# Edge gathers of 127 rows, written out, in a five-pass graph network

## The diff under test

A chunk now holds 127 edges in partitions 0 to 126. The host repeats the last edge of a chunk in partition 127, and that partition's relative destination is moved away by 1e6, so its one-hot is empty. A pass has 200 supers in 50 turns, but only 1575 chunks hold edges; GpSimd gathers these, and one chunk for each of the last three supers. Its loop is written out for all supers of all passes, and it reads indices directly from SRC or IDX3; IDXB, its copies by SyncE, and the waits for them are gone. On VectorE, far_super (windows beyond the first) moves behind the next one-hot and the node stage.

```diff
+ROWS = 127
-SUPERS = -(-E // (SUPER * SLOTS)) * SLOTS
+SUPERS = -(-E // (ROWS * GROUP * SLOTS)) * SLOTS
+FILLED = -(-E // ROWS)
@@ sync
-            for p in range(LAYERS):
-                numbers = IDX3 if p == 4 else SRC
...
-                with sp.Fori(0, TURNS) as i:
-                    for h in range(SLOTS):
-
-                        sp.wait_ge(gathered[h], slot_gathered(p, i))
-                        sp.sem_inc(sp_go, 1)
-                        sp.dma_start(IDXB[:, h, :], numbers[:, bass.ds(i * (SLOTS * GROUP) + (SLOTS + h) * GROUP, GROUP)])\
-                          .then_inc(idx_staged[h], 16)
-                        if p == 1:
-                            sp.wait_ge(pre_done, i * SLOTS + (h + 2))
...
+            with sp.Fori(0, TURNS) as i:
+                for h in range(SLOTS):
+                    sp.wait_ge(pre_done, i * SLOTS + (h + 2))
+                    sp.sem_inc(sp_go, 1)
+                    stream(i * SLOTS + (h + 2), h % 2)
@@ gpsimd
-            def gathers(p, i, h):
-
-                pool.wait_ge(idx_staged[h], i * 16 + 16 * ((TURNS + 1) * p + 1))
+            def gathers(p, s):
+
+                numbers = IDX3 if p == 4 else SRC
+                h = s % SLOTS
                 if p == 1:
-                    pool.wait_ge(mixed, i * SLOTS + (h + 1))
+                    pool.wait_ge(mixed, s + 1)
                 else:
-                    pool.wait_ge(summed, i * SLOTS + (SUPERS * p + h + 1))
-                pool.sem_inc(pool_go, 1)
-                for j in range(GROUP):
+                    pool.wait_ge(summed, SUPERS * p + s + 1)
+                filled = max(1, min(GROUP, FILLED - s * GROUP))
+                for j in range(filled):
+                    c = s * GROUP + j
                     pool.indirect_dma_start(
-                        out=G[:, h, j, 0:tabs[p].shape[1]], out_offset=None, in_=tabs[p],
-                        in_offset=bass.IndirectOffsetOnAxis(ap=IDXB[:, h, j:j + 1], axis=0),
-                    ).then_inc(gathered[h], 16)
+                        out=G[0:ROWS, h, j, 0:tabs[p].shape[1]], out_offset=None, in_=tabs[p],
+                        in_offset=bass.IndirectOffsetOnAxis(ap=numbers[0:ROWS, c:c + 1], axis=0),
+                    ).then_inc(gathered[h], 16 * (GROUP - j if j == filled - 1 else 1))
...
-                with pool.Fori(start, TURNS) as i:
-                    for h in range(SLOTS):
-                        gathers(p, i, h)
+                for s in range(SUPERS):
+                    gathers(p, s)
@@ vector
+            link(nc.vector.tensor_scalar(AWAY[:, :], PIOTA[:, :], ROWS - 0.5, NOWHERE, ALU.is_ge, ALU.mult))
+            link(nc.vector.tensor_scalar(DREL[:, 0:SUPERS, :], DREL[:, 0:SUPERS, :], AWAY[:, 0:1], None, ALU.add))
...
-                        far_super(p, i * SLOTS + h, h, m)
                         one_hot((h + 1) % 2, targets(i * SLOTS + (h + 1))).then_inc(onehot_ready, 1)
...
                         stage_of_turn(dve, turn_units, node[p], h)
+                        far_super(p, i * SLOTS + h, h, m)
```

More of the change, by code:

```diff
@@ L38 @@
 GROUP = 8
+ROWS = 127
 SUPER = GROUP * P
 SLOTS = 4
-SUPERS = -(-E // (SUPER * SLOTS)) * SLOTS
+AHEAD = SLOTS * GROUP
+SUPERS = -(-E // (ROWS * GROUP * SLOTS)) * SLOTS
 TURNS = SUPERS // SLOTS
 CHUNKS = SUPERS * GROUP
+FILLED = -(-E // ROWS)
+NOWHERE = 1e6
 UNIT = 250
@@ L53 @@
 RMAX = bass.bass_isa.ReduceOp.max
-SPANS_READY, ROWS_READY, PREP_READY, TABLES_READY = 5, 31, 33, 35
+SPANS_READY, ROWS_READY, PREP_READY, TABLES_READY = 5, 33, 35, 37
 ROWS_OUT = 4 * 16
@@ L84, in gnn_kernel @@
         INV = sb("INV", [P, 2 * UNITS])
-        SRC = sb("SRC", [P, CHUNKS + SLOTS * GROUP], I32)
-        IDX3 = sb("IDX3", [P, CHUNKS + SLOTS * GROUP], I32)
+        SRC = sb("SRC", [P, CHUNKS], I32)
+        IDX3 = sb("IDX3", [P, CHUNKS], I32)
         DREL = sb("DREL", [P, SUPERS + 1, GROUP])
@@ L93, in gnn_kernel @@
         DONE_I = sb("DONE_I", [1, TURNS + 1], I32)
-        IDXB = sb("IDXB", [P, SLOTS, GROUP], I32)
         G = sb("G", [P, SLOTS, GROUP, P])
@@ L123, in gnn_kernel @@
         PIOTA = sb("PIOTA", [P, 1])
+        AWAY = sb("AWAY", [P, 1])
         IDENT = sb("IDENT", [P, P])
@@ L200, in gnn_kernel @@
         products = sem("products")
-        idx_staged = [sem(f"idx_staged{h}") for h in range(SLOTS)]
+        first_in = sem("first_in")
         gathered = [sem(f"gathered{h}") for h in range(SLOTS)]
@@ L205, in gnn_kernel @@
         added = sem("added")
-        pool_go, act_go, dve_go = sem("pool_go"), sem("act_go"), sem("dve_go")
+        act_go, dve_go = sem("act_go"), sem("dve_go")
         pe_go, sp_go = sem("pe_go"), sem("sp_go")
@@ L248, in gnn_kernel @@
         early = [
-            (IDX3[:, 0:CHUNKS], type_c),
+            (IDX3[:, :], type_c),
             (w1[:, :], W1), (b1c[:, :], b1), (w2[:, :, :], W2.rearrange("(a p) c -> p a c", p=P)),
@@ L306, in _ @@
         def _(sp):
-            for h in range(SLOTS):
-                sp.dma_start(IDXB[:, h, :], src_c[:, h * GROUP:(h + 1) * GROUP]).then_inc(idx_staged[h], 16)
+            sp.dma_start(SRC[:, 0:AHEAD], src_c[:, 0:AHEAD]).then_inc(first_in, 16)
             sp.dma_start(DI, dst_c).then_inc(x_in, 16)
-            sp.dma_start(SRC[:, 0:CHUNKS], src_c).then_inc(src_in, 16)
+            sp.dma_start(SRC[:, AHEAD:], src_c[:, AHEAD:]).then_inc(src_in, 16)
             sp.dma_start(AGG[0:D, 0:N], xT).then_inc(loaded, 16)
@@ L343, in _ @@
             sp.reg_mov(more, 0)
-            sp.wait_ge(const_pool, 2)
-            sp.wait_ge(src_in, 16)
-            for p in range(LAYERS):
-                numbers = IDX3 if p == 4 else SRC
[L348 to L353, removed]
-                if p == 1:
[L355 to L359, removed]
-                with sp.Fori(0, TURNS) as i:
-                    for h in range(SLOTS):
-                        sp.wait_ge(gathered[h], slot_gathered(p, i))
-                        sp.sem_inc(sp_go, 1)
-                        sp.dma_start(IDXB[:, h, :], numbers[:, bass.ds(i * (SLOTS * GROUP) + (SLOTS + h) * GROUP, GROUP)])\
-                          .then_inc(idx_staged[h], 16)
-                        if p == 1:
-                            sp.wait_ge(pre_done, i * SLOTS + (h + 2))
[L369 to L373, removed]
+            sp.wait_ge(rows_out, ROWS_OUT)
+            sp.wait_ge(prep, TABLES_READY)
+            sp.wait_ge(stored[0], all_stored(0))
+            stream(0, 0)
+            stream(1, 1)
+            with sp.Fori(0, TURNS) as i:
[3 more added lines that the diff above has]
+                    stream(i * SLOTS + (h + 2), h % 2)
             sp.wait_ge(stored[4], all_stored(4))
@@ L378, in _ @@
         def _(pool):
-            nc.gpsimd.memset(SRC[:, CHUNKS:], 0).then_inc(const_pool, 1)
-            nc.gpsimd.memset(IDX3[:, CHUNKS:], 0).then_inc(const_pool, 1)
             nc.gpsimd.iota(IOTA[:, :], [[1, P]], base=0, channel_multiplier=0,
@@ L384, in _ @@
                            allow_small_or_imprecise_dtypes=True).then_inc(const_pool, 1)
-            def gathers(p, i, h):
-                pool.wait_ge(idx_staged[h], i * 16 + 16 * ((TURNS + 1) * p + 1))
+            tabs = [x, far_tab, x2_tab, h_tab, rel_tab]
+            def gathers(p, s):
+                numbers = IDX3 if p == 4 else SRC
+                h = s % SLOTS
                 if p == 1:
-                    pool.wait_ge(mixed, i * SLOTS + (h + 1))
+                    pool.wait_ge(mixed, s + 1)
                 else:
-                    pool.wait_ge(summed, i * SLOTS + (SUPERS * p + h + 1))
-                pool.sem_inc(pool_go, 1)
-                for j in range(GROUP):
+                    pool.wait_ge(summed, SUPERS * p + s + 1)
+                filled = max(1, min(GROUP, FILLED - s * GROUP))
+                for j in range(filled):
+                    c = s * GROUP + j
                     pool.indirect_dma_start(
-                        out=G[:, h, j, 0:tabs[p].shape[1]], out_offset=None, in_=tabs[p],
-                        in_offset=bass.IndirectOffsetOnAxis(ap=IDXB[:, h, j:j + 1], axis=0),
-                    ).then_inc(gathered[h], 16)
-            tabs = [x, far_tab, x2_tab, h_tab, rel_tab]
+                        out=G[0:ROWS, h, j, 0:tabs[p].shape[1]], out_offset=None, in_=tabs[p],
+                        in_offset=bass.IndirectOffsetOnAxis(ap=numbers[0:ROWS, c:c + 1], axis=0),
+                    ).then_inc(gathered[h], 16 * (GROUP - j if j == filled - 1 else 1))
+            pool.wait_ge(first_in, 16)
             for p in range(LAYERS):
@@ L408, in _ @@
                 if p == 4:
+                    pool.wait_ge(prep, TABLES_READY)
                     pool.wait_ge(stored[3], all_stored(3))
[L410 to L417, removed]
-                with pool.Fori(start, TURNS) as i:
-                    for h in range(SLOTS):
-                        gathers(p, i, h)
+                for s in range(SUPERS):
+                    gathers(p, s)
+                    if p == 0 and s == 0:
```

(22 more changed lines are left out.)

## The program it belongs to

```python
x = layernorm(x + mlp(x + segment_sum(x[src], dst)))            # pass 0
msg = relu(concat(x[src], x[dst], edge_attr) @ mW1 + mb1) @ mW2 + mb2
x = layernorm(x + mlp(concat(x, segment_sum(msg, dst))))        # pass 1
h = l2norm(mean(x[src], dst) @ Wl1 + b1 + x @ Wr1)              # pass 2
h = relu(batchnorm(h))
out = l2norm(mean(h[src], dst) @ Wl2 + b2 + h @ Wr2)            # pass 3
x = layernorm(x + l2norm(out + x))
msg = x[src] @ weight[edge_type]                                # pass 4
x = layernorm(x + segment_sum(msg, dst))
```

## Where the time went without the edit

| | before |
|---|---|
| median of three runs | 12494.06 us (12480.39 to 12505.44) |
| profiled execution, its own time | 12507.8 us |
| its span | 12505.9 us |
| GpSimd (POOL) busy | 7765.0 us, 62% |
| TensorE (PE) busy | 5054.2 us, 40% |
| VectorE (DVE) busy | 2775.6 us, 22% |
| ScalarE (ACT) busy | 1098.9 us, 9% |
| gathers | 7840, 1568 a pass |
| DMA queue of the gathers (q0) | 250880 packets, 360.16 MB, 11.5% of 16 engines |

### One profiled run, no edit

The page is one execution under the profiler, slowest core; times in us unless marked ns, Lnnn a source line. Parts: engine busy times, 40 slices in busy tenths (PEclk is TensorE's granted clock), DMA queues, the critical chain, the costliest instruction groups (busy, mean ns, idle before and its releaser), DMA issues. The chain is left out here.

```text
span 12505.9 us, 126725 instructions
## 1 busy us (share of the span) xinstructions
PE 5054.2 (40%) x23638; PEld 4124.4 (33%) x23639; DVE 2775.6 (22%) x6801; ACT 1098.9 (9%) x1845; POOL 7765.0 (62%) x7849
## 2 busy tenths in 40 slices
PE   3444444444444444433333333555555542222222
PEld 2333333343434343432222222434434432222222
DVE  2121111122222222211111112323323321111111
ACT  1111111100000000000000000111111110000000
POOL 6666666555555555556666666666666656666666
PEclk6555555566666666655555555555555555555555
DMA  2111111122222222211111111222222211111111
GB/s 60 29 28 28 28 28 28 35 64 62 62 62 64 63 61 63 61 30 25 25 25 25 25 25 30 64 64 66 65 66 65 65 45 24 24 24 24 24 24 23
DMA packets 542215, 532.95 MB, mean 43 GB/s; under 512 B 320026, under 2 KB 377412, under 8 KB 541400
## 3 DMA queue, kind: packets, MB, share of 16 engines
q0 software_dynamic: 250880, 360.16, 11.5%
q1 hardware_dynamic: 201329, 86.54, 2.8%
q10 hardware_dynamic: 89255, 80.01, 2.1%
HBM read 444.73 MB, written 77.29 MB: 42 GB/s over the span
## 5 line engine op out<-in xcount | busy, mean ns | idle before, releaser
L958 PE MATMUL PAG<-OH,G 128*64 128x96 f32 (+2 forms) x12544 | 2295.4, 370 | 2391.3 <-DVE OH L633 1023.0
L958 PEld LDWEIGHTS PAG<-OH,G 128*64 128x64 f32 (+2 forms) x12544 | 2071.4, 242 | 2633.6 <-issue 2615.9
L395 POOL DMA_INDIRECT G<-far_tab,IDXB x1568 | 1557.7, 993 | 1390.7 <-DVE HT L927 876.5
L395 POOL DMA_INDIRECT G<-h_tab,IDXB x1568 | 1589.5, 1014 | 833.2 <-issue 480.2
L395 POOL DMA_INDIRECT G<-in_x,IDXB x1568 | 1542.4, 984 | 831.4 <-issue 456.2
L395 POOL DMA_INDIRECT G<-x_tab,IDXB x1568 | 1540.8, 983 | 833.4 <-issue 522.7
L395 POOL DMA_INDIRECT G<-rel_tab,IDXB x1568 | 1532.4, 977 | 819.3 <-issue 524.4
L662 DVE TENSOR_TENSOR AGG<-AGG,PAG 64x96 f32 (+2 forms) x980 | 245.7, 251 | 4747.8 <-remote 2601.5
L633 DVE TENSOR_TENSOR OH<-IOTA,DREL 128x768 f32<-128x768 f32 x981 | 941.0, 959 | 1140.4 <-issue 1106.9
L958 PE MATMUL PH<-HT 128*128 128x128 f32 x3152 | 646.5, 354 | 1129.6 <-DVE HT L695 788.5
L958 PEld LDWEIGHTS PH<-HT 128*128 128x128 f32 x3152 | 554.0, 255 | 1254.4 <-issue 1254.0
(11 more groups left out here) (144 smaller groups left out, 4338.2 us busy)
## 6 DMA issues: line engine op xcount, KB each, us to landing
rel_tab<-STG ACTq DMA_DIRECT2D x100, 500.0 KB
HT<-dst_rows SPq DMA_DIRECT2D x198, 192.0 KB
HT<-in_efT SPq DMA_DIRECT2D x198, 128.0 KB
G<-in_x,IDXB POOLq DMA_INDIRECT x1568
G<-far_tab,IDXB POOLq DMA_INDIRECT x1568
G<-x_tab,IDXB POOLq DMA_INDIRECT x1568
G<-h_tab,IDXB POOLq DMA_INDIRECT x1568
G<-rel_tab,IDXB POOLq DMA_INDIRECT x1568
```

What stands on the lines that cost most here:

```text
L395: pool.indirect_dma_start(out=G[:, h, j, 0:tabs[p].shape[1]], out_offset=None, in_=tabs[p], in_offset=bass.IndirectOffsetOnAxis(ap=IDXB[:, ...
L958: return nc.tensor.matmul(dst, lhsT, rhs, start=start, stop=stop, skip_group_check=True)
```

## On the chip

Run time went up by 121.2%.

The changed kernel takes 27658.67 us (median of ten runs, 27650.88 to 27667.65) where the kernel before takes 12502.0 us in ten runs beside it: a ratio of 2.2122, 95% interval 2.21 to 2.2144. The forecast was 11,650 us, so it missed in direction and by a factor of 2.4.

What follows compares the result with a forecast made beforehand. GpSimd's serial gathers were taken to bound the kernel: 12,494 - 1007 (stalls) + 65 (added gathers) + 50 (nearly empty turns) = 11,600 us, put at 11,650 us for some waiting returning as waits for sums; range 10,850 to 12,650 us.

Steps and rivals of the forecast that it cites:

- took the two prices as equal: GpSimd's gathers: one of 127 rows was taken to cost the same as one of 128, about 1.3 us with issue.
- 876.5 us of waits for VectorE's mixing: GpSimd's waits in the layer that gathers from far_tab: 876.5 us belong to VectorE's mixing and stay.
- GpSimd sets the end: Whole kernel: GpSimd's gathers and idle time, 12,471 us over five layers, make up nearly the whole span.
- 1007 us of "remote" stalls: GpSimd at group boundaries in four layers: stalls read as staged-index or loop-branch waits, 1007 us together, all removed.
- The prediction's own sentence for the other side: GpSimd and VectorE stalls may share an untouched cause; stalls stay, added work gives 12,610 us; chance of slower 0.25.
- The added work: GpSimd, each layer: ten more gathers, 65 us in all, and one nearly empty turn, 50 us in all.

## Afterwards

### Why the prediction was wrong

**The main cause.** A gather of 127 rows is not the price of one of 128: GpSimd needs 2.55 us for it instead of 0.95, and its rows leave as one share (7 x 4096 + 1 x 3840 bytes, one row packet alone on its way in 88% of the time), where those of 128 leave as sixteen (16 x 2048 bytes, up to 16 at once). The kernel before with its gathers cut to 127 rows (the edges of the last partition left out) took 27362.97 us against 12236.32; the changed kernel with 128-row gathers, the 128th row counting for nothing, took 12185.34 us. The step of the prediction that failed is the one that took the two prices as equal, since "no row prices that": with no row for it, a price that enters 7890 times deserved bounds and a share of the chances. At 1.6 us each it is 12,458 us of the 15,139 us that the span grew by.

**How the rows lost their division.** The packets gave 16, 16, 4 and 1 shares for 128, 112, 124 and 127 rows, each time the largest divisor of the count up to 16; other counts were not run. With 127, whose only such divisor is 1, one share holds all rows, and the small packets read as 15 other shares of as many 4-byte pieces as that one has rows. Read so, a gather has 16 x 127 pieces instead of 16 x 8, and GpSimd's time for it grows by about 13 to 15 ns for each row of a share ((1.29 - 0.95) / 23 and (2.55 - 1.29) / 96). With 124 = 4 x 31 rows the same count gives 16 x 31 pieces and 1.29 us; with 112 = 16 x 7, 0.93 us. The rows of a share and the number of pieces grow together in all four counts, so the runs do not tell which of them costs the time. The sixteen 4-byte packets a gather are in every kernel, whatever the number of shares.

**What came on top.** With 127 rows GpSimd pauses before every eighth gather, 5131 us in all, of which 4835 us are more than ordinary issue. In return the waits at the start of a super disappear (2373 us to 302 us, which is issue alone), since TensorE and VectorE now wait for the gathers (13,394 and 8483 us, as above); among them are the 876.5 us of waits for VectorE's mixing that the prediction said would stay (with 128-row gathers 862.5 us of them did stay). 4835 less 2071 is 2764, and with 83 us less in other gaps that makes the 2681 us of added idle time.

**That GpSimd sets the end** was right, and it is what made the miss so large: the span grew by just what the gathers and the gaps between them grew by, and they are 73% and 26% of the chain that ended last.

**That 1007 us of "remote" stalls would go** was wrong too. They were read as waits for the staged index copies or for code at the loop's branch. In the changed kernel with 128-row gathers neither exists, and 892 us of such stalls remain before the first gathers of supers; against the kernel before only 51 us were gained (ratio 0.9955). The one wait left there is the one for the sums. The trace of the kernel before shows the same: each of its 253 "remote" stalls of more than 1 us ended within 0.9 us of an update of the semaphore that counts the sums, while the last recorded update from an index copy for that slot lay a median of 35 us back. By the profile's ends of matmuls, which are modelled, it was not the sum that came late but its signal. The timeline of the changed kernel with 128-row gathers, in its last pass, shows a case:

```profile
11088.32 2.82 PE L945 MATMUL PAG<-OH,G 128*64 128x96 f32 x16
...
11106.35 0.25 DVE L649 TENSOR_TENSOR AGG<-AGG,PAG 64x96 f32 x1 [17.94 <-issue]
...
11108.45 0.97 DVE L619 TENSOR_TENSOR OH<-IOTA,DREL 128x768 f32<-128x768 f32 x1 [1.85 <-issue]
...
11109.73 2.82 PE L945 MATMUL PAG<-OH,G 128*64 128x96 f32 x16 [18.58 <-issue]
11114.37 0.94 POOL L381 DMA_INDIRECT G<-rel_tab,IDX  x1 [4.99 <-remote]
```

The gather of the last line begins a super and waits for the sum of the super four back. With the sums counted in order, that is the sum of the first line, which ended at 11091.14, and not the one just before the gather. But the sums' semaphore has no update on record between 11083.11 and 11114.11, and the gather went on 0.26 us after that. Of the 280 such stalls of over 1 us in this kernel, 278 ended more than 2 us after the sum that they needed, a median of 15 us over all. VectorE's 17.94 us are of the same stretch: its sequencer, which the busy time leaves out, worked through 15 register, load and branch instructions there, and eleven of them took 0.69 to 0.71 us each. The prediction's own sentence for the other side, that GpSimd and VectorE hang on a shared cause which the change leaves alone, described this part rightly. What delays the signals and slows the sequencer is named by no row, and stays open.

**The added work**, ten gathers and one nearly empty turn a pass, estimated at 115 us, was not measured alone. It cost less than the rest of the change gave back: the kernel that has all of it and gathers 128 rows is 51 us faster than the kernel before.

### What to carry to other kernels

Before an indirect gather is given another number of partitions, factor that number: 128 and 112 rows went out as 16 shares, 124 as 4, 127 as 1, and the price on GpSimd was 0.95, 0.93, 1.29 and 2.55 us. If a row is to count for nothing, gather it all the same and make it count for nothing in the one-hot. A cost that no row of the trace prices, and that the kernel pays thousands of times on the path that sets the end, needs a bound before it is set to zero.

### What the runs showed of the hardware that was not expected

The shares without rows are not empty. With 127 rows, packets of 64 and 60 bytes add 7620 bytes to a gather (105 x 64 + 15 x 60), as much as fifteen shares of 127 four-byte pieces, and 419.75 MB went through the queue for a kernel that gathers less than the 360.16 MB of before.

With 127 rows GpSimd pauses before every eighth gather, some 4.3 us where rows have 256 bytes, so that 6.82 us pass from the start of the one before to its own (rows land in 6.2 us there); with 31 rows to a share 0.30 us lie before the eighth gathers as before the others. What the pause waits for is shown by no row, and why it stands before every eighth stays open.

A dearer gather made one pass shorter. With 124 rows the pass from far_tab took 2144.5 + 527.2 = 2671.7 us, with 128 rows 1535.6 + 1364.8 = 2900.4 us: VectorE's mixing no longer held GpSimd up (862.5 us of waits with 128 rows, none with 124).

Where gathers come fast, VectorE's control work is slow. One group of VectorE's register instructions in the changed kernel, with 128 rows (first line) and with 124 (second line): duration in ns, least/median/most.

```profile
L655 DVEq FUSED_REGOPS  x1000: 1/183/1383, 47.9 to 12194.8; - x167
```

```profile
L655 DVEq FUSED_REGOPS  x1000: 183/183/190, 51.5 to 12955.3; - x167
```

Counted over all of VectorE's register, assert and branch instructions, 1771 of 24132 took more than 0.6 us with 128 rows and 1854 with 112, and none with 124 or 127. The next recorded update of the sums' semaphore came a median of 4.6 us after a sum's end with 128 rows and 4.2 us with 112, and 0.01 us with 124 or 127. Both go with gathers that are sent out in sixteen shares one 1.25 us after another; which of the two, shares or pace, was not tried.
